# Both graphs' x loaded first, adjacency loaded by destination nodes, warm-up products moved, first score spread by transposes, and a new order of all engine programs

**Trace summary.** One profiled execution on the slowest core, in us unless ns is written; L12 is line 12 of the kernel. 1 busy time (PEld: TensorE's weight loads), 2 busy tenths in 40 slices (PEclk: granted clock), 3 DMA queues, 4 the chain that ended last, 5 costly groups with the idle time before them and its releaser, 6 DMA issues.

```text
span 129.7 us, 2472 instructions; the slowest of 8 cores (127.1 to 129.7 us)
## 1 busy us (share of the span) xinstructions
PE 120.8 (93%) x900; PEld 109.6 (84%) x901; DVE 80.9 (62%) x338; ACT 64.8 (50%) x118; POOL 20.7 (16%) x41
## 2 busy tenths in 40 slices
PE   5689776999999999999999999999999999999991
PEld 2178556989999997999998979998999999999990
DVE  0726979639879567729888637639947665333342
ACT  4031432068835456832877459994652662446420
POOL 5301242742002320002340200000400200000000
PEclk9999998599999999999999999999999999999999
DMA  3889999910000000000000000000000110000002
GB/s 104 229 162 289 334 309 316 316 66 0 0 5 0 0 3 5 0 0 3 0 5 0 0 0 0 5 0 0 0 0 0 45 44 0 0 0 5 0 0 81
DMA packets 3035, 7.53 MB, mean 58 GB/s; under 512 B 464, under 2 KB 1744, under 8 KB 2768
## 3 DMA queue, kind: packets, MB, share of 16 engines
q1 hardware_dynamic: 2736, 7.12, 18.2%
q10 hardware_dynamic: 288, 0.26, 0.6%
HBM read 6.86 MB, written 0.52 MB: 57 GB/s over the span
## 4 chain that ended last, share of the span: by engine, by line
PE 80%; DMA 10%; SPq 6%; issue 1%; ACT 0%; DVE 0%; DVEq 0%; ACTq 0%
PE wide_a L450 11%; PE wide_b L450 11%; DMA adj_b<-in_adj 10%; PE up L327 10%; PE up L329 9%; PE up L328 9%; SPq L220 6%; PE wide_b L434 6%; PE wide_a L434 6%; PE wide_b L371 4%; PE wide_b L492 3%; PE wide_a L492 3%; PE up L423 3%; PE wide_a L477 1%; PE up L450 1%; PE wide_b L477 1%
## 5 line engine op out<-in xcount | busy, mean ns | idle before, releaser
L789 ACT ACTIVATE hid<-up,later 128x256 f32<-128x256 f32 (+1 forms) x64 | 36.2, 579 | 32.4 <-PE up L329 21.7
L450 PEld LDWEIGHTS wide_a<-raw_dn,hid 128*128 128x128 f32 x128 | 16.3, 192 | 1.3 <-issue 0.5
L450 PE MATMUL wide_a<-raw_dn,hid 128*128 128x128 f32 x128 | 17.0, 276 | 0.0
L450 PEld LDWEIGHTS wide_b<-raw_dn,hid 128*128 128x128 f32 x120 | 15.5, 191 | 1.2 <-issue 0.2
L1104 DVE SCALAR_TENSOR_TENSOR xs_b<-wide_b,wsel_b,xs_b 128x128 f32<-128x128 f32 x30 | 8.5, 344 | 12.2 <-PE wide_b L450 12.2
L450 PE MATMUL wide_b<-raw_dn,hid 128*128 128x128 f32 x120 | 16.0, 276 | 0.0
L1104 DVE SCALAR_TENSOR_TENSOR xs_a<-wide_a,wsel_a,xs_a 128x128 f32<-128x128 f32 x32 | 9.1, 344 | 6.5 <-PE wide_a L450 6.5
L273 POOL TENSOR_TENSOR rstd_a<-var_a,half 128x2 f32<-128x2 f32 x8 | 6.8, 844 | 33.3 <-DVE var_a L946 33.1
L273 POOL TENSOR_TENSOR rstd_b<-var_b,half 128x2 f32<-128x2 f32 x8 | 6.1, 763 | 36.6 <-DVE var_b L946 36.6
L434 PE MATMUL wide_b<-raw_0dn,hid 128*128 128x128 f32 x64 | 9.9, 278 | 0.0
L434 PE MATMUL wide_a<-raw_0dn,hid 128*128 128x128 f32 x64 | 9.9, 278 | 0.0
(11 more groups left out here) (228 smaller groups left out, 256.3 us busy)
## 6 DMA issues: line engine op xcount, KB each, us to landing
adj_a<-in_adj SPq DMA_DIRECT2D x2, 512.0 KB, 7.4
adj_b<-in_adj SPq DMA_DIRECT2D x2, 512.0 KB, 11.5
raw_up<-in_w1up SPq DMA_DIRECT2D x1, 1024.0 KB, 15.5
raw_dn<-in_w1dn SPq DMA_DIRECT2D x1, 1024.0 KB, 18.1
raw_0up<-in_w0up SPq DMA_DIRECT2D x1, 512.0 KB, 9.9
raw_0dn<-in_w0dn SPq DMA_DIRECT2D x1, 512.0 KB, 9.9
later<-in_later SPq DMA_DIRECT2D x1, 471.0 KB, 13.1
consts<-in_consts SPq DMA_DIRECT2D x1, 288.0 KB, 8.8
```

The costliest lines, as they stand in the source:

```text
L450: return mm(summed_in(g, u // PER_E1, t), hid[:, n % HELD, at], raw_dn[:, u * D:(u + 1) * D], start=start, stop=stop, skip_group_check=True)
L789: act(hid[:, n % HELD, at], up[n % 2][:, at], func, bias=col(bias, u, u + 1)).then_inc(hid_ok, 1)
```

**Timings so far.**

| what | before |
|---|---|
| time, median of 3 runs | 129.82 us (129.72 to 129.92) |
| profiled execution, slowest core (core 0) | span 129.7 us, spans of the cores 127.1 to 129.7 us |
| TensorE products / weight loads | 120.8 us (93%) / 109.6 us (84%) |
| VectorE / ScalarE / GpSimd | 80.9 / 64.8 / 20.7 us |
| chain that ended last | TensorE 80%, DMA 10%, the DMA-issuing queue 6% |
| TensorE's idle time by what it waited for | xn_a from VectorE 1.9 us, warm-up data from GpSimd 1.3 us, adj_b 1.1 us, xt_b from ScalarE 0.8 us |
| fetched / stored | 6.86 MB / 0.52 MB |

**Computes.**

```python
def _L0_gnn_ref(x, adj, weight, bias):
    adj_norm = adj / (jnp.sum(adj, axis=-1, keepdims=True) + EPS)
    h_neigh = jnp.einsum('bnm,bmf->bnf', adj_norm, x)
    h_concat = jnp.concatenate([x, h_neigh], axis=-1)
    h = jnp.einsum('bnk,ko->bno', h_concat, weight) + bias
    return jax.nn.relu(h)

def _L0_ffn_ref(x, router_w, router_b, W1, b1, W2, b2):      # 32 experts of 32 hidden, one chosen
    logits = xf @ router_w.T + router_b
    idx = jnp.argmax(logits, axis=-1)
    h = relu(einsum('nd,ndh->nh', xf, take(W1, idx)) + take(b1, idx))
    return relu(einsum('nh,nhd->nd', h, take(W2, idx)) + take(b2, idx))

def _L1_gnn_ref(x, adj, mask, W, b, a1, a2, att_b):
    h = jnp.einsum('bni,di->bnd', x, W) + b
    s1 = h @ a1
    s2 = h @ a2
    logits = s1[:, :, None] + s2[:, None, :] + att_b
    att = jax.nn.sigmoid(logits) * adj
    att = att * mask[:, :, None] * mask[:, None, :]
    att = att / (jnp.sum(att, axis=-1, keepdims=True) + 1e-08)
    return jnp.einsum('bij,bjd->bid', att, h) * mask[:, :, None]

def _L1_ffn_ref(x, gamma, beta, Wr, br, W1, b1, W2, b2):     # 8 experts of 256 hidden, two chosen
    xn = (x - mu) * rsqrt(var + EPS) * gamma + beta
    top_vals, top_idx = top_k(xn @ Wr + br, 2);  w = softmax(top_vals)
    return sum over e of (gelu(xn @ W1[e] + b1[e]) @ W2[e] + b2[e]) * w_full[..., e]

x = x + _L0_gnn_ref(_layernorm(x), adj, ...)      # x: 16 graphs x 512 nodes x 128
x = x + _L0_ffn_ref(_layernorm(x), ...)
x = x + _L1_gnn_ref(_layernorm(x), adj, nodemask, ...)
x = x + _L1_ffn_ref(_layernorm(x), ...)
```

**Change tried.**

- The queue brings x of both graphs first, then A's adjacency; B's adjacency comes ahead of the first down weights instead of behind them.
- Each half of the adjacency now holds half of the destination nodes for all sources. In a partition that is four pieces of 1 KB instead of one of 4 KB. `gather0` has two parts of 8 products each, where it had three of 4, 4 and 8.
- 14 warm-up products as before, but 13 in a row at the start and one later; before, 10 at the start and four single ones.
- `first_score` no longer multiplies a 128 x 128 matrix of weights with the turned rows; `project1` computes both scores as two more columns, VectorE copies the first one (`s1c`), and four transposes of a broadcast column spread it. `score_weights` multiplies with 2 columns instead of 130.
- The high and low parts of the first up weights are made in two cuts, each with its own place in the programs.
- The programs of TensorE, ScalarE, VectorE and GpSimd have a new order throughout; of TensorE's the diff shows the beginning, of VectorE's the beginning too.

```diff
 ENDING = len(UNITS) - PER_E1
 HELD = 10
 W1_CUTS = 4
+W0_CUTS = 2
+CUT0 = E0 * H0 // W0_CUTS
+CUT0_UNITS = C0N // W0_CUTS
 CUT = E1 * H1 // W1_CUTS
 CUT_UNITS = C1N // W1_CUTS
 
 
 FIRST_COLS = [("ident", P), ("wg0", 2 * D), ("g0row", D)]
-LATER_COLS = [("rw0", E0), ("rb0", E0), ("number", E0), ("b0", C0N), ("b20", D), ("wg1", D + 1), ("w1n", D),
-              ("a1a2", D + 2), ("brep", D), ("attb", 1), ("mask", G * NT), ("g1row", D), ("rw1", E1), ("rb1", E1),
+LATER_COLS = [("rw0", E0), ("rb0", E0), ("number", E0), ("b0", C0N), ("b20", D), ("wg1", D + 1), ("a1a2", D + 2),
+              ("w1n", D), ("brep", D), ("attb", 1), ("mask", G * NT), ("g1row", D), ("rw1", E1), ("rb1", E1),
               ("b1", C1N), ("gamma", 1), ("beta", 1), ("b21", D)]
...
@@ -224,24 +227,24 @@
             load(eng, xs[g][:, at], x_d[g, :, at], x_in[h][g])
 
         def load_adj(eng, g, h):
-            at = slice(h * HT, (h + 1) * HT)
-            load(eng, adj[g][:, at], adj_d[g][:, at], adj_in[h][g])
+            at = slice(h * HN, (h + 1) * HN)
+            load(eng, adj[g][:, :, at], adj_d[g][:, :, at], adj_in[h][g])
 
 
         @block.sync
         def _(eng):
             load_x(eng, A, 0)
             load_x(eng, A, 1)
+            load_x(eng, B, 0)
+            load_x(eng, B, 1)
             load_adj(eng, A, 0)
             load_adj(eng, A, 1)
-            load_x(eng, B, 0)
-            load_x(eng, B, 1)
             load(eng, raw_0up[:, :], w0up_d, w0up_in)
             load(eng, later[:, 0:EARLY_N], later_d[:, 0:EARLY_N], early_in)
             load(eng, consts[:, :], consts_d[:, 0:CHOICE_N], choice_in)
-            load(eng, raw_0dn[:, :], w0dn_d, w0dn_in)
             load_adj(eng, B, 0)
             load_adj(eng, B, 1)
+            load(eng, raw_0dn[:, :], w0dn_d, w0dn_in)
             load(eng, later[:, EARLY_N:], later_d[:, EARLY_N:], later_in)
             load(eng, raw_up[:, :], w1up_d, w1up_in)
             load(eng, raw_dn[:, :], w1dn_d, w1dn_in)
...
@@ -360,26 +363,24 @@
                               start=True, stop=True)
                 last.then_inc(z_ps[g], 1)
 
-            def gather0(g, part):
+            def gather0(g, h):
 
                 need("pool_set", pool_set, POOL_SET)
-                need(f"ysb_ok{g}", ysb_ok[g], min(part + 1, HALVES))
-                need(f"adj_in{g}{min(part, 1)}", adj_in[min(part, 1)][g], 16)
-                sources = (range(0, HT), range(HT, NT), range(NT))[part]
-                for t in range(HT) if part < 2 else range(HT, NT):
-                    for k in sources:
+                need(f"ysb_ok{g}", ysb_ok[g], HALVES)
+                eng.wait_ge(adj_in[h][g], 16)
+                for t in range(h * HT, (h + 1) * HT):
+                    for k in range(NT):
                         last = mm(tiles[g][:, t, 0:D + 1], adj[g][:, k, t * P:(t + 1) * P], vals[g][:, k, :],
                                   start=(k == 0 and t % HT == 0), stop=(k == NT - 1), skip_group_check=True)
-                if part:
-                    last.then_inc(agg0_ps[g], 1)
+                last.then_inc(agg0_ps[g], 1)
 
             def score_weights():
 
                 need("later_in", later_in, 16)
                 need(f"sel0_t_ok{A}", sel0_t_ok[A], 1)
-                mm(tr[A][:, 0:D + 2], col("w1n"), col("a1a2"), start=True, stop=True)
-                mm(tr[A][:, CW:CW + 2], col("brep"), col("a1a2", D - 1, D + 1), start=True, stop=True
-                   ).then_inc(scores_ps, 1)
+                a12 = col("a1a2", D - 1, D + 1)
+                mm(tr[A][:, 0:2], col("w1n"), a12, start=True, stop=True)
+                mm(tr[A][:, CW:CW + 2], col("brep"), a12, start=True, stop=True).then_inc(scores_ps, 1)
 
             def route0(g, h):
                 need("early_in", early_in, 16)
...
@@ -405,7 +406,7 @@
                     eng.wait_ge(hid_ok, n - 1)
                 if kind == "K":
                     need(f"xt_lo{g}", xt_lo[g], h + 1)
-                    need("w0up_ok", w0up_ok, 1)
+                    need("w0up_ok", w0up_ok, u // CUT0_UNITS + 1)
                 else:
                     need(f"xt_lo{g}", xt_lo[g], 2 * HALVES)
                     need("w1up_ok", w1up_ok, u // CUT_UNITS + 1)
@@ -474,14 +475,16 @@
                 need("scores_ok", scores_ok, 1)
                 eng.wait_ge(xt_ok[g], 2 * HALVES + h + 1)
                 for t in range(h * HT, (h + 1) * HT):
-                    last = mm(tiles[g][:, t, 0:D + 1], xt[g][:, t * P:(t + 1) * P], col("wg1"), start=True, stop=True)
+                    last = mm(tiles[g][:, t, 0:D + 2], xt[g][:, t * P:(t + 1) * P], col("wg1", 0, D + 2), start=True, stop=True)
                 last.then_inc(h_ps[g], 1)
 
             def first_score(g):
 
-                need("scores_ok", scores_ok, 1)
-                eng.wait_ge(xt_ok[g], 3 * HALVES)
-                mm(tr[g][:, :], wv1[:, :], xt[g][:, :], start=True, stop=True).then_inc(s1_ps[g], 1)
+                eng.wait_ge(s1_ok[g], 1)
+                for t in range(NT):
+                    last = nc.tensor.transpose(tr[g][:, t * P:(t + 1) * P], s1c[g][:, t:t + 1].to_broadcast([P, P]),
+                                               col("ident"))
+                last.then_inc(s1_ps[g], 1)
 
             def gather1(g, j):
...
             eng.wait_ge(pool_set, 1)
-            keep_warm(10)
+            keep_warm(13)
             turn(0, A, 0)
-            keep_warm(1)
             turn(0, A, 1)
             project0(A, 0)
+            project0(A, 1)
             project_own(A)
-            project0(A, 1)
             gather0(A, 0)
+            turn(0, B, 0)
+            turn(0, B, 1)
             gather0(A, 1)
-            gather0(A, 2)
-            turn(0, B, 0)
-            keep_warm(1)
             project0(B, 0)
-            turn(0, B, 1)
-            keep_warm(1)
             project0(B, 1)
             project_own(B)
+            gather0(B, 0)
             turn(1, A, 0)
-            gather0(B, 0)
+            keep_warm(1)
             route0(A, 0)
             gather0(B, 1)
-            gather0(B, 2)
             turn_choice0(A, 0)
             up_products(0)
+            take_out(0)
             up_products(1)
-            take_out(0)
             take_out(1)
-            score_weights()
+            down0(0)
             up_products(2)
-            turn(1, A, 1)
             take_out(2)
             up_products(3)
-            down0(0)
             take_out(3)
+            down0(1)
+            turn(1, A, 1)
+            down0(2)
+            up_products(4)
             route0(A, 1)
-            up_products(4)
-            down0(1)
+            down0(3)
             take_out(4)
             up_products(5)
-            down0(2)
             take_out(5)
+            score_weights()
+            turn(1, B, 0)
             up_products(6)
-            down0(3)
             take_out(6)
             up_products(7)
+            take_out(7)
+            down0(4)
+            down0(5)
             turn_choice0(A, 1)
-            down0(4)
-            take_out(7)
             up_products(8)
-            turn(1, B, 0)
+            up_products(9)
             take_out(8)
-            down0(5)
-            up_products(9)
...
-            def up0_rounded():
-                eng.wait_ge(w0up_in, 16)
-                act(w0up[0][:, :], raw_0up[:, :], ACT.Copy).then_inc(w0up_hi, 1)
+            def up0_rounded(c):
+                at = slice(c * CUT0, (c + 1) * CUT0)
+                need("w0up_in", w0up_in, 16)
+                act(w0up[0][:, at], raw_0up[:, at], ACT.Copy).then_inc(w0up_hi, 1)
 
             def up1_rounded(c):
                 at = slice(c * CUT, (c + 1) * CUT)
@@ -807,12 +807,13 @@
             load(eng, first[:, 2 * P:FIRST_N], first_d[:, 2 * P:FIRST_N], first_in)
             eng.wait_ge(pool_set, POOL_SET)
             act(table[:, :], half[:, 0:1], ACT.Sigmoid)
+
             whole(0, A, 0)
             whole(0, A, 1)
             neighbours(A, 0)
             neighbours(A, 1)
-            up0_rounded()
             whole(0, B, 0)
+            up0_rounded(0)
             whole(0, B, 1)
             neighbours(B, 0)
             neighbours(B, 1)
...
@@ -1018,16 +1020,20 @@
             def scores_of(g):
 
                 need("scores_ok", scores_ok, 1)
-                eng.wait_ge(h_ps[g], HALVES)
-                v.tensor_scalar(s2c[g][:, :], tiles[g][:, :, D], score_c[:, 0:1], None, ALU.add).then_inc(s2_ok[g], 1)
+                need(f"h_ps{g}", h_ps[g], HALVES)
+                v.tensor_copy(s1c[g][:, :], tiles[g][:, :, D]).then_inc(s1_ok[g], 1)
+                v.tensor_scalar(s2c[g][:, :], tiles[g][:, :, D + 1], score_c[:, 0:1], None, ALU.add
+                                ).then_inc(s2_ok[g], 1)
 
             def hidden1(g):
                 need("later_in", later_in, 16)
+                need(f"h_ps{g}", h_ps[g], HALVES)
                 v.tensor_tensor(vals[g][:, :, 0:D], tiles[g][:, :, 0:D], rows("g1row", D), ALU.add
```

(190 more changed lines are left out.)

138 lines of the change are left out of this document (63 added, 75 removed).

**Outcome.** Faster: a run takes 0.77% less time than it did.

The kernel after takes 128.64 us (median of 5 runs, 128.18 to 129.03) against 129.74 us (5 runs, 129.49 to 129.92). The ratio is 0.9923, 95% interval 0.990 to 0.9946: 1.0 us faster by the ratio, 1.1 us by the medians. The profiled execution has core spans of 125.7 to 126.8 us; of before they were 127.1 to 129.7 us.

A forecast was written before the change was run, and what follows sets the result against it. The prediction took the begin of TensorE's dense stretch, held back by B's adjacency, and its product time to bound the kernel: 129.8 - 2.0 (begin) - 0.9 (scores) + 0.6 (given back) = 127.5 us, range 125.8 to 129.5.

The forecast's parts named there:

- the dense stretch sets the end, and its begin decides: From about 26.4 us on TensorE never rests, so the end depends on when that stretch begins and its product time.
- B's adjacency holds back the begin: Ahead of the dense stretch: the chain waits for B's adjacency until 21.7 us; 512 KB less ahead lands it 1.6 us earlier.
- VectorE's rows as a second bound: Before the first expert products: A's normalised rows came only at 19.06 us, so the dense stretch begins near 24.4 us.
- The gain of 2.0 us at the begin: Start of the dense stretch: near 24.4 us instead of about 26.4 us, gaining 2.0 us.
- For the products alone: B's gather: products alone would be through at 22 to 23 us, some 3.5 to 4 us earlier, not all expected.
- The gain of 0.84 us from the transposes and 0.1 us from the narrow weights: Within the dense stretch: cheaper first scores save 0.84 us for two graphs; narrower score weights may give another 0.1 us.
- The 0.6 us given back to A's later adjacency and to waits in the new order: A's adjacency comes 0.8 us later and TensorE may wait in the new order; about 0.6 us lost.
- The rival, pieces of 1 KB that move slowly and a clock that stays low: Slow adjacency delays A's path, clock stays low beyond 25 us; with stalls in the new order 130.6 us; slower 0.14.

**Why the prediction was right on the side and wrong on the size.**

**The main cause.** The change made the kernel 1.1 us faster (129.74 to 128.64 us) since TensorE begins its dense stretch of expert products 1.6 us earlier on the median core (22.57 for 24.20 us). The stretch from there to the end took 103.47 us before and 103.48 us after; in it a saving of 0.65 us and a loss of 0.6 us cancel. The earlier begin has several parts that need each other. With x of both graphs first, VectorE no longer stands 2.14 us (core 2) for B's x ahead of A's sum. With the adjacency in halves by destination, A's first two tiles are complete from half of it, and half of B's gather runs before A's rows are turned. With B's adjacency ahead of the first down weights, TensorE waits only 0.3 to 0.9 us for that half, where with the weights ahead it waits 1.6 to 3.0 us (range over the eight cores). Undone alone in the kernel after, the halves by destination cost 2.6 us at the start and bring 131.46 us, and the place of the down weights costs 2.5 us and brings 132.55 us; both are slower than the kernel before (ratios 1.0112, 1.007 to 1.0155, and 1.0169, 1.0081 to 1.0257). Done alone in the kernel before, the place of the down weights gave nothing (ratio 0.9988, 0.9965 to 1.0012), and both x first with VectorE's new order began 0.9 us earlier but took 0.35% longer. The saving inside the dense stretch is needed too: with the old first score put back in the kernel after, TensorE still began at 22.79 us, but the stretch took 104.10 us and the time was that of before (ratio 0.9988, 0.9969 to 1.0007). Not tried alone were putting B's x back behind A's adjacency in the kernel after, the new place and size of VectorE's remainder of the first up weights, and TensorE's new order. The second of these bears on A's normalised rows: in every core of the kernel before and of all kernels with its VectorE order for this step, VectorE stood 0.59 us for a GpSimd power of 1.60 us; in the kernel after and its variants the power took 0.70 us and there was no wait. How much of the begin that is worth stays open.

**That the dense stretch sets the end, and its begin decides: right.** In every one of the eleven kernels, time follows the begin and the length of this stretch, which is 103.5 to 104.5 us on the median core, and TensorE hardly rests in it. The lower clock of some cores is not what the change removed: in the kernel before, the cores at full clock averaged 127.2 to 127.6 us, by the chip, and those of the kernel after 126.1 us.

**That B's adjacency holds back the begin: wrong, and this is the step that failed.** It was read from one core, core 0, the slowest of the profiled execution, with a wait of 1.1 us for the adjacency and 24 records in 4.56 us at a clock of 0.70. On cores 1 to 7 of the same trace TensorE did not wait for it; on core 2 it waited for A's normalised rows from VectorE. With the down weights put behind B's adjacency and nothing else, for which this step gave 1.6 us, that adjacency landed 1.1 us earlier and the time moved by nothing (ratio 0.9988). In its place the runs show VectorE's path: TensorE waited 0.6 to 0.7 us for the normalised rows of A that the experts need, on all eight cores, and with both x first and B's statistics early the begin came 0.9 us sooner. The prediction did name VectorE's rows as a second bound, but took it for the cap of the gain and not for the bound itself.

**The gain of 2.0 us at the begin: too large, and near only by luck.** It was 26.4 less 24.4 us, and both are about 2 us too high. The prediction left A's rows where they were; in truth TensorE turned them earlier, at 18.5 to 19.6 us for 19.0 to 20.3 us, half of B's gather was done by then, and the dense stretch began at 22.57 us. Measured were 1.6 us from the median core's 24.20 us; an estimate from the mean spans of all compared executions less the dense stretch gives 1.1 to 1.5 us, by the chip. For the products alone the prediction said 3.5 to 4 us; its own figures give 3.4 to 4.4 us. Counted from core 0's 26.32 us, where the prediction started, the begin moved by 3.8 us, but that core was no measure for the time: over the runs of before the slowest core's span was 127.8 to 128.4 us and not the 129.7 us of the profiled execution. After the change the slowest core's mean span is 126.7 us, which is 1.1 to 1.7 us less by the chip that one compares with, and the timed runs give 1.1 us.

**The gain of 0.84 us from the transposes and 0.1 us from the narrow weights: mis-sized.** The old first score cost 0.66 us a graph from start to start and not 0.86 us, which had the tail of its last record in it; the four transposes cost 0.40 us. The narrow weights gave nothing: their products take 0.49 us in the new order and 0.68 us in the old one, with 130 columns as with 2. Putting the old score back in the new order lengthened the dense stretch by 0.65 us, so the whole part is worth 0.65 us and not 0.94 us.

**The 0.6 us given back to A's later adjacency and to waits in the new order: about right in size, for half of the reason.** A's adjacency landed 0.6 us later (11.76 for 11.16 us), but that is not where the time went, as its first half, at 10.1 us, is enough to begin with. With the old score in the new order, the dense stretch is 104.10 us for 103.47 us before. By records, start to start, mean of five cores:

| products | before | new order, old score |
|---|---|---|
| pushing down the experts not chosen | 2.86 us | 3.43 us |
| second gather | 6.89 us | 7.14 us |
| turns of the rows | 2.16 us | 2.29 us |
| choice weights and biases of the last layer | 0.87 us | 1.07 us |
| first down products | 14.47 us | 14.19 us |
| weights of the scores | 0.68 us | 0.49 us |
| all records | 100.31 us | 100.93 us |

0.4 us of the first row lie behind one product, where TensorE waits for ScalarE's hidden values ahead of the first down product. What the score part saves and what the order costs cancel, which is why the dense stretch looks untouched. So in the sum of -2.0, -0.9 and +0.6 us, the measured terms are -1.6, -0.65 and +0.6 us by the profiled executions; the timed difference is smaller again, 1.1 us, since those are median cores of two single executions, the slowest core sets the time, and the time lies 1.8 us above the slowest core's span before and 1.9 us after.

**The rival, pieces of 1 KB that move slowly and a clock that stays low: did not come.** With halves by source put back in the kernel after, the same loads in pieces of 4 KB landed later and not earlier: the last ones at 12.45 us (A) and 19.20 us (B), for 11.76 and 18.39 us in pieces of 1 KB. From 15 to 20 us, in which B's adjacency comes, the queue moved 348 to 373 GB/s on the eight cores after. The mean granted clock of the cores after is 0.998 to 1.000. Its second half was near, though: with halves by source in the new order the clock did fall (0.80 and 0.86 from 10 to 20 us on core 3), and 59% of the cores showed it. The Trainium skill, "TensorE: Matmul & The Clock Gate", section "HAM oscillation", tells of a kernel in which a wait for DMA lets the clock fall and the next products start slow. By that rule, the trace agrees: behind a wait of 2.87 us, 16 records took 3.44 us, where without it they took 1.95 us. The length of one wait does not settle it, though: with the down weights put back ahead of B's adjacency, 16 records behind a wait of 3.01 us took 2.02 us at a clock of 1.00, and core 0 of before fell to 0.70 with no single wait above 1.3 us.

**Why a faster begin did not pay in the old order.** With both x first and VectorE's new order there, the mean core gained, but A's adjacency came later, TensorE waited for it (1.4 us on core 2), a third of the cores instead of a sixth had a lower clock, and one of them was the slowest in 8 of 10 runs. On core 2 ScalarE also waited 1.46 us for the last layer's up weights, in front of work that TensorE needed. Rounding those weights later, together with the queue edit, made the dense stretch 103.6 us on every core. What is left open is why the kernel after shows no core with a lower clock: with the warm-up products alone moved as in the change, 12% of the cores still had it, for 25%, so they are at most a part of it.

**What to carry to other kernels.**

Before a bound is taken from the slowest core of one profile, look at the same wait on all cores: here the slowest core, with a low clock in its gather, showed a wait that the seven others did not have. Fixed programs on several engines can have bounds that lie within a microsecond of each other; here two of them, removed one at a time, gained nothing or lost, and each part had to be judged with the others in place. Split an input so that the first complete piece of work needs only the first piece of it, and fill the idle time of the engine that comes next with work whose input can be fetched early.

**What the runs showed of the hardware.**

- A short GpSimd power of 128x2 values took 0.70 us alone and 1.60 us where VectorE ran a subtraction of 1.22 us with two operands in SBUF (starts at 17.21 us and 17.04 us on core 2 of before; 1.60 us on all eight cores). The Trainium skill, "SBUF — State Buffer", section "Who interferes with whom", says that a VectorE instruction with two SBUF inputs contends with a GpSimd instruction that reads SBUF; the two rows agree, and after the change, where the same power runs beside other work, it took 0.70 us again.
- Where TensorE's clock fell to its lower level, 1.2 GHz, the products behind cost about 1.5 us more: 16 records 3.44 for 1.95 us behind a wait of 2.87 us, 24 records 4.56 for 2.92 us on core 0 of before. It did not fall behind every such wait: single waits of 2.53 to 3.01 us on five cores left it at 1.00, and it fell on core 0 of before with none above 1.3 us. Cores with a mean clock under 0.99 were 0.1 to 2.0 us slower than the others of the same kernel, 0.3 to 1.6 us in the kernel before.
- Pieces of 1 KB in a partition landed no later than pieces of 4 KB: B's last adjacency piece came at 18.39 us against 19.20 us, with all else in the queue equal. Why they came earlier is not shown.
- The device time was 1.8 us above the slowest core's mean span for the kernel before and those made from it, and 1.9 us for the kernel after and those made from it.
